# The softmax's division taken out of the attended rows and carried as a factor into the layer norm

## The chip, the cores and the metric

The kernel runs on the 8 cores of one Trainium2 chip. Every core gets the whole input, rolled so that its own two of the sixteen samples come first, computes what needs all samples for itself, and writes the two samples it owns. The cores exchange nothing. The time is device microseconds of the slowest core. Within a core, TensorE (PE) multiplies and writes PSUM, VectorE (DVE) and ScalarE (ACT) read PSUM and work elementwise, GpSimd (POOL) works on SBUF alone, and SyncE (SP) starts DMAs. Each engine works through its own queue in order, and the queues meet at semaphores.

## The reference

A sample is 512 rows of 128. Four layers run one after the other, each followed by a residual and a layer norm without weights:

```
x = _layernorm(x + L0(x, adj, ...))      # eight Euler steps of a graph diffusion
x = _layernorm(x + L1(x, adj, ...))      # graph convolution, two batch norms over all samples
x = _layernorm(x + L2(x, adj, ...))      # causal attention, mask added from adj
x = _layernorm(x + L3(x, adj, ...))      # two graph products, then LSTMs over windows of 1 to 4 rows
```

The change lies in the third line:

```
qkv = x @ Wqkv ; q, k, v = split(qkv)
scores = q @ k^T / sqrt(128) + adj ; scores above the diagonal = -1e30
attn = softmax(scores) ; y = attn @ v ; return y @ Wo
_layernorm(x): m = mean(x) ; v = var(x) ; return (x - m) / sqrt(v + 1e-05)
```

With e = exp(scores - max) and s = the sum of e over a row, the attended row is (e @ v @ Wo) / s.

## The kernel before

The kernel is written engine by engine: five functions in one block (`sp`, `pool`, `act`, `dve`, `pe`), each with its instructions in the order in which they run. No planner orders anything; the order is the order of the lines, and what crosses engines is a `wait_ge` on a named semaphore.

The first two layers take the span up to about 417 us. From the second layer norm on, a core works on its own two samples b = 0 and 1 (`OWN`), each of four tiles of 128 rows (`NT`), and each with four PSUM banks, `ps[:, 4 * b + 0..3, :]`. The third layer goes like this:

- The second layer norm leaves x2 in `x2s` (DVE, `half_stats` L1276 to 1288 and `normalised` L1290 to 1294, in halves of two tiles; GpSimd's `power`, L471 to 475, makes the inverse root). TensorE turns x2, multiplies it by the folded query and key matrix, makes the scores, and multiplies x2 by the folded value and output matrix (`values`), whose result ScalarE copies to `vs`.
- DVE adds the mask and finds the row maxima (L1325); ScalarE takes the exponentials in place (L754), and its accumulator leaves each row's sum in `es`. Semaphore `a_p` counts these.
- TensorE turns the exponentials (`turn_weights`), DVE and ScalarE copy them to `pT`, and DVE takes `rs = 1 / es` (L1336). DVE then makes the low parts `Tl` of the turned adjacency (`third_matrix_low`).
- TensorE multiplies the exponentials by `vs` into bank 4b+3: 10 products of 128x128 for each sample, since the causal half is skipped (L1871). It signals `a_pv` once a sample.
- DVE's `attended` (L1345) reads that bank, scales by `rs` and adds x2 into `yb`. `attended_stats` takes the statistics from `yb` and adds epsilon into `ve2`; GpSimd makes `rstd2`; `third_input` writes the normalised rows into `xn`.
- ScalarE rounds `xn` to `x3h` (L517), DVE's `third_low` takes the rest, `x3l` (L836 through `sub`).

DVE's order around the change is

```
attended(0)
attended_stats(0)
attended(1)
third_input(0)
attended_stats(1)
third_low(0)
third_input(1)
third_low(1)
```

On TensorE the attention's products are followed by four preloads of bias rows into banks 4b+1 and 4b+2 (L1891, L1892), and then by `adjacent` for sample 0 and 1: four pairs of products with the high part x3h (L1879, L1880; each tile waits for its semaphore `k_hi`), and then four with the low part (L1883), which wait for `k_lo`. Then come wg0 (L1902), wg1 (L1906), the second adjacency product and the LSTMs; each of these steps passes through ScalarE or DVE on its way to the next.

On GpSimd the powers of the second and of the third layer norm stand in one loop (`for n, out_v in enumerate((rstd, rstd2))`), and nothing else is queued between them. Constants: `ident` is the 128x128 identity in float32, `EPS` is 1e-5.

Of the kernel before, what the change touches and what calls it, by code (L numbers as in the profile page):

```python
# [28 lines left out]
ALU = mybir.AluOpType  # L29
AX = mybir.AxisListType  # L30

P = 128
B, N, D = 16, 512, 128
CORES = 8
OWN = B // CORES
NT = N // P
# [12 lines left out]
EPS = 1e-5  # L49
# [41 lines left out]
def build(nc, ins, out):  # L91
    ctx = ExitStack()
    with ctx:
# [6 lines left out]
        ps = ctx.enter_context(nc.psum_tensor("banks", [P, 8, 512], F32))  # L100
# [4 lines left out]
        xn = sb("xn", [P, NT, B, D])  # L105
        adjT = sb("adjT", [P, NT, N])
        ident = sb("ident", [P, P])
# [20 lines left out]
        stats2 = sb("stats2", [P, 2, 4, 6])  # L128
        mv2 = sb("mv2", [P, 2, 4, 2])
        ve2 = sb("ve2", [P, 2, 4])  # L130
# [175 lines left out]
        def rows4(v):  # L306

            return [v[:, k * P:(k + 1) * P] for k in range(4)]
# [130 lines left out]
        @block.gpsimd  # L439
        def _(pool):  # L440

            pool.memset(ident[:, :], 0.0).then_inc(s["c_ident"], 1)
            pool.memset(mhalf[:, :], -0.5).then_inc(s["c_const"], 1)
            for f, (a, z) in enumerate(FOLDS):
                pool.memset(fin[:, :, 0, 3 * f:3 * f + 1], float((z - a) * N)).then_inc(s["c_const"], 1)
            pool.wait_ge(s["c_ident"], 1)
            pool.affine_select(out=ident[:, :], in_=ident[:, :], compare_op=ALU.not_equal, fill=1.0, base=0,
                               pattern=[[-1, P]], channel_multiplier=1).then_inc(s["c_ident"], 1)
            pool.wait_ge(s["c_const"], 3)

            def inv_sqrt(out_v, ve_v, var_v, eps, s_in, n, s_ve, s_rs):

                e = mhalf[:, 0:ve_v.shape[-1]]
                pool.wait_ge(s_in, n)
                pool.nop(nofuse=True)
                pool.tensor_scalar(ve_v, var_v, eps, None, ALU.add).then_inc(s_ve, 1)
                pool.wait_ge(s_ve, n)
                pool.tensor_tensor(out_v, ve_v, e, ALU.pow).then_inc(s_rs, 1)


            pool.wait_ge(s["d_deg"], 3)
            pool.tensor_tensor(dg[:, 5, :], dg[:, 4, :], mhalf[:, 0:4], ALU.pow).then_inc(s["d_inv"], 1)


            for g in range(GROUPS):
                for t in range(NT):
                    inv_sqrt(zrs[:, t, :], zve[:, t, :], zmv[:, t, :, 1], EPS,
                             s["ln_ag"], 4 * g + t + 1, s["ln_ve"], s["ln_rs"])


            def power(out_v, ve_v, s_ve, n, s_rs):  # L471

                pool.wait_ge(s_ve, n)
                pool.tensor_tensor(out_v, ve_v, mhalf[:, 0:ve_v.shape[-1]], ALU.pow).then_inc(s_rs, 1)

            def batch_norm_scale(c):

                pool.wait_ge(s["bn_ve"], c + 1)
                pool.tensor_tensor(brs[:, c:c + 1], bve[:, c:c + 1], mhalf[:, 0:1], ALU.pow)\
                    .then_inc(s["bn_rs"], 1)  # L480

            for h in range(HT):
                batch_norm_scale(h)


            pool.wait_ge(s["ld_adjm"], 16)
            for t in range(NT):
                blk = adjm[:, t, t * P:(t + 1) * P]
                pool.affine_select(out=blk, in_=blk, compare_op=ALU.is_ge, fill=NEG, base=0,
                                   pattern=[[-1, P]], channel_multiplier=1).then_inc(s["a_msk"], 1)  # L490

            batch_norm_scale(HT)


            for n, out_v in enumerate((rstd, rstd2)):
                for b in range(OWN):
                    for half in range(2):
                        at_ = slice(2 * half, 2 * half + 2)
                        power(out_v[:, b, at_], (ve, ve2)[n][:, b, at_], s["l_ve"], 2 * (OWN * n + b) + half + 1,
                              s["l_rs"])  # L500


            most = SKIPS - 1
            for b in range(OWN):
                power(zrs[:, b, 0:most], zve[:, b, 0:most], s["z_ve"], b + 1, s["z_rs"])
                pool.wait_ge(s["z_nb"], b + 1)
                for c in range(most):
                    pool.tensor_scalar(zc[:, b, c, :], zc[:, b, c, :], zrs[:, b, c:c + 1], znm[:, b, c:c + 1],
                                       ALU.mult, ALU.add).then_inc(s["z_ap"], 1)
            for b in range(OWN):  # L510
                power(zrs[:, b, most:], zve[:, b, most:], s["z_ve"], OWN + b + 1, s["z_rs"])
# [321 lines left out]
        def _(dve):  # L833
# [442 lines left out]
            def half_stats(tiles, st, m, v, n):  # L1276

                dve.nop(nofuse=True)
                for k in range(2):
                    ins_ = dve.bn_stats(st[:, k, :], tiles[k])  # L1280
                ins_.then_inc(s["l_st"], 1)
                dve.wait_ge(s["l_st"], n)
                dve.nop(nofuse=True)
                for k in range(2):
                    ins_ = dve.bn_aggr(m[:, k, :], st[:, k, :])
                ins_.then_inc(s["l_ag"], 1)
                dve.wait_ge(s["l_ag"], n)
                dve.tensor_scalar(v, m[:, :, 1], EPS, None, ALU.add).then_inc(s["l_ve"], 1)

            def normalised(dst, src, m, r, s_ap):  # L1290

                for k in range(2):
                    dve.tensor_scalar(dst[k], src[k], m[:, k, 0:1], r[:, k:k + 1], ALU.subtract, ALU.mult)\
                       .then_inc(s_ap, 1)
# [36 lines left out]
            for b in range(OWN):  # L1331
                dve.wait_ge(s["a_pt"], b + 1)
                dve.tensor_copy(pT[:, b, 1, :], ps[:, 4 * b + 1, :]).then_inc(s["a_ptv"], 1)
                if b == 0:
                    dve.tensor_copy(pT[:, b, 0, :], ps[:, 4 * b, :]).then_inc(s["a_ptv"], 1)
                dve.reciprocal(rs[:, b, :], es[:, b, :]).then_inc(s["a_ri"], 1)  # L1336
            for k in range(1, NT):
                third_matrix_low(k)

            def attended(b):  # L1340

                dve.wait_ge(s["a_ri"], b + 1)
                dve.wait_ge(s["a_pv"], b + 1)
                for k, row in enumerate(rows4(yb[:, b, :])):
                    dve.scalar_tensor_tensor(row, ps[:, 4 * b + 3, k * P:(k + 1) * P], rs[:, b, k:k + 1],  # L1345
                                             x2s[:, b, k * P:(k + 1) * P], ALU.mult, ALU.add).then_inc(s["a_y"], 1)

            def attended_stats(b):

                dve.wait_ge(s["a_y"], NT * (b + 1))  # L1350
                for half in range(2):
                    at_ = slice(2 * half, 2 * half + 2)
                    half_stats(rows4(yb[:, b, :])[at_], stats2[:, b, at_], mv2[:, b, at_], ve2[:, b, at_],
                               2 * (OWN + b) + half + 1)

            def third_input(b):

                for half in range(2):
                    at_ = slice(2 * half, 2 * half + 2)
                    dve.wait_ge(s["l_rs"], 2 * (OWN + b) + half + 1)  # L1360
                    normalised([xn[:, k, b, :] for k in range(NT)][at_], rows4(yb[:, b, :])[at_], mv2[:, b, at_],
                               rstd2[:, b, at_], s["a_x3"])

            def third_low(b):

                dve.wait_ge(s["k_hi"], NT * (b + 1))
                three = x3h[:, b, :].rearrange("p (t d) -> p t d", t=NT)
                sub(three, x3l[:, b, :].rearrange("p (t d) -> p t d", t=NT), batch(xn, b), "k_lo")

            attended(0)  # L1370
            attended_stats(0)
            attended(1)
            third_input(0)
            attended_stats(1)
            third_low(0)
            third_input(1)
            third_low(1)

# [156 lines left out]
        def _(pe):  # L1535
# [327 lines left out]
            for b in range(OWN):  # L1863
                pe.wait_ge(s["a_vs"], b + 1)
                pe.wait_ge(s["a_pts"], 2 * b + 1)
                pe.wait_ge(s["a_ptv"], 2 + b)
                for k in range(NT):
                    for j in range(k + 1):
                        bank, c = COLPACK[j]
                        c += (k - j) * P  # L1870
                        mm = pe.matmul(ps[:, 4 * b + 3, k * P:(k + 1) * P], pT[:, b, bank, c:c + P],  # L1871
                                       vs[:, b, j * P:(j + 1) * P], start=(j == 0), stop=(j == k))
                mm.then_inc(s["a_pv"], 1)

            def adjacent(dst, hi, lo, s_hi, s_lo, n, blocks=1):
# [189 lines left out]
```

## Time and profile before

| | |
|---|---|
| runs shown | 509.68, 509.19, 509.66 us; median 509.66 |
| profiled execution's own time | 509.6 us |
| its span on the slowest core (core 3) | 507.4 us |
| spans of the eight cores | 506.5 to 507.4 us |
| mean granted TensorE clock of the cores | 0.997 to 0.999 of full speed |
| busy: PE, DVE, ACT, POOL | 97%, 60%, 44%, 7% of the span |

The page of the profile counts an engine as busy from the first to the last moment of an instruction. Matmul records overlap, since the engine is pipelined: what a product costs is read from the distance between the starts of two of them, not from the length of one. All times inside the kernel are microseconds from the start of core 3's span.

### The profile page before, as it was taken

The numbers are of one execution on the slowest core, as the hardware profiler recorded it, in microseconds if no ns is written. First come the engines' busy times: TensorE is split into PE (matmuls) and PEld (weight loads), VectorE is DVE, ScalarE is ACT, GpSimd is POOL, SyncE is SP. The second block draws the span as 40 slices with busy tenths as digits, with TensorE's granted clock in tenths as the row PEclk, the third lists the DMA queues.
The fourth block names the chain that finished last, engine by engine and source line by source line (L and its number), as shares of the span: only waits on it lengthen the run. The fifth ranks groups of instructions, "written<-read, shape, count | busy, mean of one in ns | idle before, by whom it ended". The sixth has DMA issues, their size and how long they took to land.

```text
span 506.9 us, 6551 instructions; the slowest of 8 cores (506.5 to 507.4 us)
## 1 busy us (share of the span) xinstructions
PE 491.7 (97%) x2342; PEld 408.7 (81%) x2342; DVE 301.8 (60%) x819; ACT 223.5 (44%) x466; POOL 36.2 (7%) x67
## 2 busy tenths in 40 slices
PE   6999999999999999999999999999999999999995
PEld 5788999899899898898998987788875456777894
DVE  6868545454565454654545678666666457843575
ACT  6633222212162121432222414685558975366774
POOL 0000000000120000300001101100001002200003
PEclk9999999999999999999999999999999999999999
DMA  8403121101101122022000000014004000010001
GB/s 174 140 21 64 41 43 41 43 1 43 41 1 45 39 41 45 0 43 41 0 2 0 1 0 2 1 35 133 1 1 103 0 1 2 1 41 3 1 0 42
DMA packets 15344, 16.17 MB, mean 32 GB/s; under 512 B 1104, under 2 KB 10960, under 8 KB 15312
## 3 DMA queue, kind: packets, MB, share of 16 engines
q1 hardware_dynamic: 15312, 15.76, 13.4%
q8 instruction: 18, 0.29, 0.2%
q14 instruction: 14, 0.11, 0.1%
HBM read 14.70 MB, written 0.52 MB: 30 GB/s over the span
## 4 chain that ended last, share of the span: by engine, by line
PE 87%; DVE 6%; ACT 3%; issue 1%; DMA 1%; POOL 1%; SPq 0%; POOLq 0%; DVEq 0%; ACTq 0%
PE banks L1542 16%; PE banks L1543 16%; PE banks L1544 16%; PE banks L1784 5%; PE banks L1674 5%; PE banks L1676 5%; PE banks L1675 5%; PE banks L1571 4%; PE banks L1939 3%; ACT wide L805 2%; PE banks L1537 1%; DMA adj_rows<-in_adj 1%; PE banks L1824 1%; PE banks L1883 1%; PE banks L1983 1%
## 5 line engine op out<-in xcount | busy, mean ns | idle before, releaser
L1544 PE MATMUL banks<-Eh,Vl 128*128 128x384 f32 x192 | 64.3, 335 | 0.0
L1542 PE MATMUL banks<-Eh,Vh 128*128 128x384 f32 x192 | 64.3, 335 | 0.0
L1543 PE MATMUL banks<-El,Vh 128*128 128x384 f32 x192 | 64.2, 335 | 0.0
L1544 PE MATMUL banks<-Mh,xl 128*128 128x512 f32 x128 | 50.1, 391 | 0.0
L1542 PE MATMUL banks<-Mh,xh 128*128 128x512 f32 x128 | 50.1, 391 | 0.0
L1543 PE MATMUL banks<-Ml,xh 128*128 128x512 f32 x128 | 50.0, 391 | 0.0
L1020 DVE TENSOR_TENSOR S<-banks,Cb 128x256 f32<-128x256 f32 x64 | 27.1, 423 | 37.3 <-PE banks L1544 37.3
L517 ACT ACTIVATE S2h<-S 128x512 fp32r<-128x512 f32 (+1 forms) x19 | 10.7, 565 | 80.5 <-DVE xn L1022 80.5
L579 ACT ACTIVATE xn<-xn,znm,zrs 128x128 f32<-128x128 f32 x64 | 26.4, 484 | 34.6 <-DVE znm L995 34.6
L517 ACT ACTIVATE Vh<-banks 128x512 fp32r<-128x512 f32 x32 | 19.2, 599 | 45.5 <-PE banks L1544 45.5
L836 DVE TENSOR_TENSOR Vl<-banks,Vh 128x512 fp32r<-128x512 f32 x32 | 22.1, 691 | 27.7 <-ACT Vh L517 27.7
L1542 PEld LDWEIGHTS banks<-Eh,Vh 128*128 128x128 f32 x192 | 36.1, 188 | 0.6
L1543 PEld LDWEIGHTS banks<-El,Vh 128*128 128x128 f32 x192 | 36.0, 188 | 0.6
L1544 PEld LDWEIGHTS banks<-Eh,Vl 128*128 128x128 f32 x192 | 36.0, 188 | 0.0
L805 ACT ACTIVATE wide<-banks,lbias 128x128 f32<-128x128 f32 (+3 forms) x72 | 26.0, 424 | 7.5 <-PE banks L1983 6.3
L1784 PE MATMUL banks<-r,kept 128*128 128x512 f32 x64 | 27.7, 593 | 0.8 <-ACT r L717 0.8
L1544 PEld LDWEIGHTS banks<-Mh,xl 128*128 128x128 f32 x128 | 24.0, 188 | 5.1
L1543 PEld LDWEIGHTS banks<-Ml,xh 128*128 128x128 f32 x128 | 24.0, 188 | 4.7
L1542 PEld LDWEIGHTS banks<-Mh,xh 128*128 128x128 f32 x128 | 24.0, 188 | 4.6
L517 ACT ACTIVATE leaph<-tsum 128x512 fp32r<-128x512 f32 x16 | 10.1, 632 | 35.9 <-DVE tsum L1041 35.9
L704 ACT ACTIVATE y<-banks,kept 128x512 f32<-128x512 f32 x32 | 20.5, 685 | 11.6 <-PE banks L1544 10.4
L1542 PE MATMUL banks<-Ah,x1h 128*128 128x512 f32 x64 | 25.2, 394 | 0.1
(266 smaller groups left out, 1064.8 us busy)
## 6 DMA issues: line engine op xcount, KB each, us to landing
xs<-in_x SPq DMA_DIRECT2D x16, 256.0 KB, 2.9
xsT<-in_xT SPq DMA_DIRECT2D x16, 256.0 KB, 4.5
LW<-in_lw SPq DMA_DIRECT2D x4, 512.0 KB, 7.6
adj_rows<-in_adj SPq DMA_DIRECT2D x4, 256.0 KB, 4.9
adjT<-in_adjT SPq DMA_DIRECT2D x1, 1024.0 KB, 10.2
adjm<-in_adj SPq DMA_DIRECT2D x1, 1024.0 KB, 6.8
spare<-xn SPq DMA_DIRECT2D x16, 32.0 KB, 1.8
early<-in_later SPq DMA_DIRECT2D x1, 384.0 KB, 9.4
```

The costliest lines, as they stand in the source:

```text
L517: act.activation(dst, src, ACT.Copy, **kw).then_inc(s[name], 1)
L579: ins_ = act.activation(row, row, ACT.Identity, scale=zrs[:, t, b:b + 1], bias=znm[:, t, b:b + 1])
L805: act.activation(ga[:, u, gt, 0:n], gate(u, gt, p, st), ACT.Tanh if gt == 2 else ACT.Sigmoid, bias=lbias[:, p, gt:gt + 1]).then_inc(lstm[" ...
L836: dve.tensor_tensor(lo, full, hi.bitcast(F32), ALU.subtract).then_inc(s[name], 1)
L1020: dve.tensor_tensor(S12[:, t, :, u, :], ps[:, bank, D:3 * D].rearrange("p (j d) -> p j d", j=2), Cb[:, t, D:3 * D].rearrange("p (j d) -> p ...
L1542: pe.matmul(dst, lh, rh, start=(k == 0), stop=False)
L1543: pe.matmul(dst, lh, rl, start=False, stop=False)
L1544: mm = pe.matmul(dst, ll, rh, start=False, stop=(k == len(pairs) - 1))
L1674: pe.matmul(dst, mh, sh[:, k, :], start=(k == 0), stop=False)
L1675: pe.matmul(dst, mh, sl[:, k, :], start=False, stop=False)
L1676: mm = pe.matmul(dst, ml, sh[:, k, :], start=False, stop=(k == NT - 1))
L1784: mm = pe.matmul(ps[:, 2 + u, :], w2t[:, h, :], r1[:, u, h, :], start=(h == 0), stop=(h == HT - 1))
```

## The change

The layer norm of x2 + o / s, with s a number for each row, equals that of s x2 + o with epsilon times s squared. After the change the attended rows stay undivided. GpSimd multiplies x2 by `es` into `yb`, tile by tile, after `a_p` (`weighted_rows`, put into its queue ahead of the third norm's powers). TensorE adds `yb` to the attended product with one further product per tile, ident times `yb`, in the same accumulation; each waits for its tile by `a_y`. `rs` now holds `EPS * es * es`, and DVE adds it to the variance where it added `EPS`. `attended` is gone; the statistics and the normalisation read the bank instead of `yb`, and the order on DVE is by halves.

```diff
--- before.py
+++ after.py
@@ -492,7 +492,19 @@
             batch_norm_scale(HT)
 
 
+            def weighted_rows(b):
+
+
+                pool.wait_ge(s["a_p"], NT * (b + 1))
+                for k in range(NT):
+                    cols_ = slice(k * P, (k + 1) * P)
+                    pool.tensor_scalar(yb[:, b, cols_], x2s[:, b, cols_], es[:, b, k:k + 1], None, ALU.mult)\
+                        .then_inc(s["a_y"], 1)
+
             for n, out_v in enumerate((rstd, rstd2)):
+                if n:
+                    for b in range(OWN):
+                        weighted_rows(b)
                 for b in range(OWN):
                     for half in range(2):
                         at_ = slice(2 * half, 2 * half + 2)
@@ -1333,32 +1345,40 @@
                 dve.tensor_copy(pT[:, b, 1, :], ps[:, 4 * b + 1, :]).then_inc(s["a_ptv"], 1)
                 if b == 0:
                     dve.tensor_copy(pT[:, b, 0, :], ps[:, 4 * b, :]).then_inc(s["a_ptv"], 1)
-                dve.reciprocal(rs[:, b, :], es[:, b, :]).then_inc(s["a_ri"], 1)
+                dve.scalar_tensor_tensor(rs[:, b, :], es[:, b, :], EPS, es[:, b, :], ALU.mult, ALU.mult)\
+                   .then_inc(s["a_ri"], 1)
             for k in range(1, NT):
                 third_matrix_low(k)
 
-            def attended(b):
-
+            def attended_rows(b):
+
+                return rows4(ps[:, 4 * b + 3, :])
+
+            def attended_stats(b, half):
+
+
+                at_ = slice(2 * half, 2 * half + 2)
+                n = 2 * (OWN + b) + half + 1
+                dve.wait_ge(s["a_pv"], b + 1)
                 dve.wait_ge(s["a_ri"], b + 1)
-                dve.wait_ge(s["a_pv"], b + 1)
-                for k, row in enumerate(rows4(yb[:, b, :])):
-                    dve.scalar_tensor_tensor(row, ps[:, 4 * b + 3, k * P:(k + 1) * P], rs[:, b, k:k + 1],
-                                             x2s[:, b, k * P:(k + 1) * P], ALU.mult, ALU.add).then_inc(s["a_y"], 1)
-
-            def attended_stats(b):
-
-                dve.wait_ge(s["a_y"], NT * (b + 1))
-                for half in range(2):
-                    at_ = slice(2 * half, 2 * half + 2)
-                    half_stats(rows4(yb[:, b, :])[at_], stats2[:, b, at_], mv2[:, b, at_], ve2[:, b, at_],
-                               2 * (OWN + b) + half + 1)
+                dve.nop(nofuse=True)
+                for k in range(2 * half, 2 * half + 2):
+                    ins_ = dve.bn_stats(stats2[:, b, k, :], attended_rows(b)[k])
+                ins_.then_inc(s["l_st"], 1)
+                dve.wait_ge(s["l_st"], n)
+                dve.nop(nofuse=True)
+                for k in range(2 * half, 2 * half + 2):
+                    ins_ = dve.bn_aggr(mv2[:, b, k, :], stats2[:, b, k, :])
+                ins_.then_inc(s["l_ag"], 1)
+                dve.wait_ge(s["l_ag"], n)
+                dve.tensor_tensor(ve2[:, b, at_], mv2[:, b, at_, 1], rs[:, b, at_], ALU.add).then_inc(s["l_ve"], 1)
 
             def third_input(b):
 
                 for half in range(2):
                     at_ = slice(2 * half, 2 * half + 2)
                     dve.wait_ge(s["l_rs"], 2 * (OWN + b) + half + 1)
-                    normalised([xn[:, k, b, :] for k in range(NT)][at_], rows4(yb[:, b, :])[at_], mv2[:, b, at_],
+                    normalised([xn[:, k, b, :] for k in range(NT)][at_], attended_rows(b)[at_], mv2[:, b, at_],
                                rstd2[:, b, at_], s["a_x3"])
 
             def third_low(b):
@@ -1367,12 +1387,12 @@
                 three = x3h[:, b, :].rearrange("p (t d) -> p t d", t=NT)
                 sub(three, x3l[:, b, :].rearrange("p (t d) -> p t d", t=NT), batch(xn, b), "k_lo")
 
-            attended(0)
-            attended_stats(0)
-            attended(1)
+            attended_stats(0, 0)
+            attended_stats(0, 1)
             third_input(0)
-            attended_stats(1)
+            attended_stats(1, 0)
             third_low(0)
+            attended_stats(1, 1)
             third_input(1)
             third_low(1)
 
@@ -1868,8 +1888,11 @@
                     for j in range(k + 1):
                         bank, c = COLPACK[j]
                         c += (k - j) * P
-                        mm = pe.matmul(ps[:, 4 * b + 3, k * P:(k + 1) * P], pT[:, b, bank, c:c + P],
-                                       vs[:, b, j * P:(j + 1) * P], start=(j == 0), stop=(j == k))
+                        pe.matmul(ps[:, 4 * b + 3, k * P:(k + 1) * P], pT[:, b, bank, c:c + P],
+                                  vs[:, b, j * P:(j + 1) * P], start=(j == 0), stop=False)
+                    pe.wait_ge(s["a_y"], NT * b + k + 1)
+                    mm = pe.matmul(ps[:, 4 * b + 3, k * P:(k + 1) * P], ident[:, :], yb[:, b, k * P:(k + 1) * P],
+                                   start=False, stop=True)
                 mm.then_inc(s["a_pv"], 1)
 
             def adjacent(dst, hi, lo, s_hi, s_lo, n, blocks=1):
```

## Rows read from the trace of the kernel before

**Rows 1.** The page's chain that ended last: shares of the span by engine.

```profile
PE 87%; DVE 6%; ACT 3%; issue 1%; DMA 1%; POOL 1%; SPq 0%; POOLq 0%; DVEq 0%; ACTq 0%
```

**Rows 2.** The chain in order of time: start us, us, what.

```profile
434.55 1.48 DVE Tl L836 x3
...
436.25 1.13 DVE yb L1345 x4
...
443.40 0.60 DVE x3l L836
...
444.05 1.20 PE banks L1883 x4
```

**Rows 3.** Timeline, TensorE, 433 to 448: start us, us, line, out<-in, count.

```profile
433.57 4.63 PE L1871 MATMUL banks<-vs,wide 128*128 128x128 f32 x40
...
438.04 1.02 PE L1891 MATMUL banks<-Bm,ident 128*128 128x512 f32 x2
...
441.23 0.64 PE L1879 MATMUL banks<-Th,x3h 128*128 128x512 f32 x1
...
443.09 0.39 PE L1880 MATMUL banks<-Tl,x3h 128*128 128x512 f32 x1
...
444.05 1.20 PE L1883 MATMUL banks<-Th,x3l 128*128 128x512 f32 x4 [0.57 <-DVE x3l L836]
...
445.08 0.39 PE L1879 MATMUL banks<-Th,x3h 128*128 128x512 f32 x1
...
446.90 1.08 PE L1883 MATMUL banks<-Th,x3l 128*128 128x512 f32 x4
...
447.81 1.97 PE L1902 MATMUL banks<-a,kept 128*128 128x512 f32 x4
```

**Rows 4.** Timeline, VectorE, third layer norm, 439 to 446.

```profile
439.36 1.13 DVE L1345 SCALAR_TENSOR_TENSOR yb<-banks,rs,low 128x128 f32<-128x128 f32 x4
...
440.40 1.11 DVE L1293 TENSOR_SCALAR xn<-yb,mv,rstd 128x128 f32<-128x128 f32 x4
...
443.31 0.68 DVE L836 TENSOR_TENSOR x3l<-xn,x3h 128x512 fp32r<-128x512 f32 x1
...
443.91 1.27 DVE L1293 TENSOR_SCALAR xn<-yb,mv,rstd 128x128 f32<-128x128 f32 x4
...
445.56 0.69 DVE L836 TENSOR_TENSOR x3l<-xn,x3h 128x512 fp32r<-128x512 f32 x1 [0.38 <-ACT x3h L517]
```

**Rows 5.** Timeline, TensorE: identity products of second_input, transposes of the exponentials.

```profile
413.62 0.59 PE L1757 MATMUL banks<-xn,ident 128*128 128x256 f32 x2
...
414.05 0.61 PE L1760 MATMUL banks<-ident,kept 128*128 128x128 f32 x4
...
432.48 1.25 PE L1537 MATMUL banks<-ident,wide 128*128 128x128 f32 x10
```

**Rows 6.** Timeline, VectorE, second layer norm of sample 0, read from PSUM.

```profile
417.81 0.50 DVE L1280 BATCH_NORM_STATS2 stats<-banks 128x6 f32<-128x128 f32 x2 [0.57 <-PE banks L1799]
...
418.69 0.17 DVE L1288 TENSOR_SCALAR ve<-mv 128x2 f32<-128x2 f32 x1
...
421.28 0.48 DVE L1280 BATCH_NORM_STATS2 stats<-banks 128x6 f32<-128x128 f32 x2
```

**Rows 7.** Timeline, ScalarE: last exponentials of both samples, rounding of sample 0.

```profile
429.17 0.39 ACT L754 ACTIVATE wide<-wide,nmx 128x128 f32<-128x128 f32 x1
...
432.05 0.39 ACT L754 ACTIVATE wide<-wide,nmx 128x128 f32<-128x128 f32 x1
...
440.77 1.08 ACT L517 ACTIVATE x3h<-xn 128x128 fp32r<-128x128 f32 x4 [5.61 <-DVE xn L1293]
```

**Rows 8.** GpSimd: one line's durations ns (min/median/max), then powers in its timeline.

```profile
L508 POOL TENSOR_SCALAR spare<-spare,zrs,znm x6: 443/448/613, 495.9 to 503.5; 128x128 f32<-128x128 f32 x6
...
438.59 0.69 POOL L474 TENSOR_TENSOR rstd<-ve,mhalf 128x2 f32<-128x2 f32 x1 [14.54 <-DVE ve L1288]
...
443.48 1.07 POOL L474 TENSOR_TENSOR rstd<-ve,mhalf 128x2 f32<-128x2 f32 x1 [0.25 <-DVE ve L1288]
```

## The prediction

> **What bounds the kernel now.** I read the chain of waits first, then TensorE's rows against time in the stretch that the diff touches, then VectorE's, ScalarE's and GpSimd's rows there. In the chain the reader is to see how little of the span is not TensorE: 87% is PE and 6% DVE [rows 1]. So the question is in which of the two the changed stretch lies. From about 434 us to 444 us it lies on VectorE: the last of the third matrix's low parts, then the scalar_tensor_tensor that scales the attended rows and adds x2, then two statistics passes and the low part x3l of batch 0, and at 444.05 us the chain passes back to TensorE and stays there [rows 2].
>
> TensorE's own rows show why that is deceptive [rows 3]. It runs from 433.57 without a pause through the 40 attention records, the preloads of Bm and bg1r and the eight high-part records of batch 0; the last of these starts at 443.09. Then it stands still for x3l. Records of this adjacency product start 0.2275 us apart (12 of them from 445.08 to 447.81). The next should have started at 443.32 and started at 444.05, 0.73 late; the first four low-part records then take 1.03 (444.05 to 445.08) where the four of batch 1 take 0.91 (446.90 to 447.81), 0.12 more lost in the restart. The long VectorE chain thus costs TensorE 0.85 us, and no more can be won by shortening it. All else that TensorE has to do before 447.81 is its own work, in order.
>
> **The change part by part.**
>
> *TensorE gains eight identity products.* A float32 product of the source is two records: the 10 products per batch of the attention are 40 records for two batches [rows 3], and in second_input one product against ident of 256 columns is recorded twice, two be2c products four times [rows 5]. Transposes are the exception, 10 for 10 [rows 5]. The new products are plain float32 products of 128x128, so 8 become 16 records. The 40 like them take 438.04 - 433.57 = 4.47 us, 0.112 each; the 10 transposes, which have four waits among them, take 0.109 each (432.48 to 433.57) [rows 3, 5]. 16 x 0.112 = 1.79 us (1.74 at 0.109). They stand in TensorE's queue before the preloads, and no idle time lies between 433.57 and 443.32, so none of it is hidden.
>
> *The eight waits for a_y.* If the row is there, the nearest case is the transposes' waits: nothing. If each broke the run as the restart at 444.05 did, 8 x 0.12 = 0.96. A wait can't gain. I take nothing, since those waits stand between products of the same shape on the same engine.
>
> *GpSimd gains eight tensor_scalar of 128x128* (x2 times the exponents' sum, both in SBUF). Nearest are the six tensor_scalar of the last layer norm: 443 ns at least, 448 in the middle, 613 at most [rows 8]; above that I set as a bound the 1.07 that the last power took instead of 0.69 beside VectorE's work [rows 8]. I take 0.45. The sums of batch 0 are there when its last exponential (429.17, 0.39) has left its accumulator, about 429.8, those of batch 1 at about 432.65 [rows 7]. Rows: 429.8 to 431.6 and 432.65 to 434.45. TensorE wants the first row of batch 0 at 433.57 + 2 x 0.112 = 433.8, that of batch 1 at 433.57 + 30 x 0.112 = 436.9 and its last at 439.6. Hidden, with over 2 us to spare at both batches. GpSimd's queue has next the powers of the third norm, first wanted after 437, so nobody queues behind the rows.
>
> The trace shows GpSimd stretched beside VectorE: the power of 443.48 took 1.07 while x3l and the normalisation ran [rows 4, 8]. The Trainium skill (SBUF — State Buffer, Who interferes with whom) says that a VectorE instruction with two inputs in SBUF and a GpSimd one that reads SBUF don't share the port but block each other for a whole instruction. By that, batch 1's rows could stand behind the three subtractions Tl. At worst all four then begin at 436.3, where these end [rows 2], and land at 436.75, 437.2, 437.65 and 438.1, against a need at 436.9, 437.6, 438.5 and 439.6: the sum stays, and only the first rival's chance rises.
>
> *VectorE loses* eight scalar_tensor_tensor (1.13 per batch, [rows 2, 4]); the reciprocal becomes one small scalar_tensor_tensor and the add of epsilon one small tensor_tensor, each about the 0.17 of the old epsilon row [rows 6], at most twice that. Statistics and normalisation now read PSUM; the second layer norm did just that, and two halves of statistics and normalisation took 421.28 - 417.81 = 3.47 [rows 6]. Its start is now set by TensorE: batch 0's 28 records end at 433.57 + 27 x 0.112 + 0.275 = 436.9, where VectorE comes free at 436.3. So: 437.0 + 3.47 = 440.45 for batch 0's xn; the next half of statistics takes 1.05 (418.69 + 0.17 - 417.81); ScalarE's copies end 0.34 after the last xn (440.77 + 1.08 against 441.51), so they are past; x3l 0.68. The low part of batch 0 stands at 442.2, 1.8 earlier than the 443.99 of before [rows 4].
>
> *What is late next.* TensorE reaches the low part at 441.23 + 1.79 + 8 x 0.2275 = 444.85, so x3l waits for it by 2.6 us. For batch 1, a whole norm after 442.2, the copy and x3l give at most 442.2 + 3.47 + 0.34 + 0.69 = 446.7, against TensorE's need at 444.85 + 12 x 0.2275 = 447.6. The 0.85 of idle is gone and TensorE is the bound of the whole stretch.
>
> *Sum.* + 1.79 - 0.85 = + 0.94 us at the point where the first wg0 product starts (447.81 before, 448.75 after). From there the work is a relay of TensorE, ScalarE and VectorE started by that product, so the delay is passed to the end. The profiled execution took 509.6 (span 507.4), its fellow of the runs shown 509.66 in the middle: no difference that matters. 509.6 + 0.94 = 510.5. Own range: 1.74 - 0.85 = + 0.9 to 1.79 + 0.96 - 0.85 = + 1.9.
>
> **Rivals.**
>
> *The weighted rows come too late* (the slower side). TensorE then stands at a_y with the preloads and both adjacency products queued behind. It decides where the eight rows, from 429.8, miss 439.6: above 9.8 / 8 = 1.22 us each. At 1.6 the last lands at 442.6, 3.0 late: 513.5. For it: GpSimd was stretched once, by the port. Against: 613 ns is the longest of six rows of this kind [rows 8], half of what it takes.
>
> *The identity products are one record each*, as the transposes are. Then + 0.89 - 0.85 = + 0.04: 509.6. For it: ident stands on one side in both. Against: the products with ident in second_input are two records [rows 5].
>
> *TensorE hides the products and the freed wait is the whole effect*: - 0.85, 508.7. For it: the chain of waits runs over VectorE until 444 [rows 2]. Against: TensorE's records have no gap in which 16 more could stand [rows 3]. It would still be under 0.2%.
>
> **How the numbers follow.** A measurement of this kernel can tell 0.2%, 1.02 us, from no change; the line on the slow side is 510.68. My forecast is 0.17% above, just short of it. Chances: forecast 0.80, rows late 0.07, single records 0.07, products hidden 0.06. Of the forecast's 0.80 I put 0.48 under the line and 0.32 over it, since the unknown waits can only add and the three runs of before lie 0.5 apart. Same: 0.48 + 0.07 + 0.02 = 0.57; slower: 0.32 + 0.07 = 0.39; faster: 0.04, the hidden case with the luck of a run. The range 509.4 to 511.3 takes in the single records and most of the waits' cost, and leaves out the late rows, the hidden products and the far ends.
>
> **What would show it.** 56 records at the attention's line and the new one, 16 of them against ident, 0.11 apart, and preloads that start about 1.8 later after the attention's first record. No idle time of TensorE before the low parts of batch 0; x3l done over 2 us before them. GpSimd's eight rows near 0.45 and done before 435. From the attention's first record to the first wg0 product 15.2 us where it was 14.24. Wrong would be: a wait of TensorE for GpSimd, 8 records instead of 16, or a TensorE that still waits for x3l.

## The result and the profile after

The changed kernel takes 510.85 us (median of 13 runs) against 509.66 us (13 runs): ratio 1.0023, 95% interval 1.0015 to 1.0031. It is slower by 0.23%, 1.2 us. One of the 13 runs of each kernel was slow, with the cores of one die at a lower granted clock (550.23 and 573.66 us); ratios of times and spans of cores are compared without such runs.

| | before | after |
|---|---|---|
| median time | 509.66 us | 510.85 us |
| span of the slowest core in the profiled execution | 507.4 us (core 3) | 509.1 us (core 7) |
| spans of the eight cores | 506.5 to 507.4 us | 507.4 to 509.1 us |
| first record of the attention to first wg0 product, all cores | 14.24 to 14.28 us | 15.16 to 15.19 us |
| from there to the end of the span, all cores | 59.49 to 59.65 us | 59.54 to 59.93 us |

The last two rows are differences of starts, read on each core by itself: the attention's first record (`vs,wide`), the first wg0 product (`a,kept`) and the span. On the slowest core of before they are 433.57 and 447.81 [rows 3].

TensorE's timeline of the changed kernel, core 7, abridged (start us, us, engine, line, out<-in, count):

```profile
434.31 0.39 PE L1891 MATMUL banks<-vs,wide 128*128 128x128 f32 x2
434.54 0.39 PE L1894 MATMUL banks<-yb,ident 128*128 128x128 f32 x2
...
440.34 0.39 PE L1894 MATMUL banks<-yb,ident 128*128 128x128 f32 x2
440.57 1.02 PE L1914 MATMUL banks<-Bm,ident 128*128 128x512 f32 x2
...
445.63 0.40 PE L1903 MATMUL banks<-Tl,x3h 128*128 128x512 f32 x1
445.86 1.07 PE L1906 MATMUL banks<-Th,x3l 128*128 128x512 f32 x4
446.77 0.39 PE L1902 MATMUL banks<-Th,x3h 128*128 128x512 f32 x1
...
448.58 1.08 PE L1906 MATMUL banks<-Th,x3l 128*128 128x512 f32 x4
449.50 1.97 PE L1925 MATMUL banks<-a,kept 128*128 128x512 f32 x4
```

Every tile's products are followed by a pair of records against ident. From 434.31 to the first preload at 440.57 there are 56 records in 6.26 us, 0.112 each; before, it was 4.47 us for 40 [rows 3]. The low part of sample 0 (the prediction's batch 0) starts 0.23 us after the last record of the high part, where 0.96 lay between these starts before [rows 3], and its four records take 0.91 us instead of 1.03.

The instructions that touch `yb`, grouped (durations in ns: least, middle, most; first and last start):

```profile
L1894 PE MATMUL banks<-yb,ident x16: 275/275/275, 434.5 to 440.5; 128*128 128x128 f32 x16
...
L501 POOL TENSOR_SCALAR yb<-low,es x8: 597/602/614, 430.5 to 435.1; 128x128 f32<-128x128 f32 x8
```

There are sixteen records for eight products, and rows of 0.60 us on GpSimd. VectorE's and GpSimd's timelines, abridged:

```profile
433.37 2.34 POOL L501 TENSOR_SCALAR yb<-low,es 128x128 f32<-128x128 f32 x4 [0.51 <-ACT wide L766]
433.73 0.15 DVE L1348 SCALAR_TENSOR_TENSOR rs<-es 128x4 f32<-128x4 f32 x1
...
435.12 0.37 DVE L1348 SCALAR_TENSOR_TENSOR rs<-es 128x4 f32<-128x4 f32 x1
...
437.74 0.68 DVE L1366 BATCH_NORM_STATS2 stats<-banks 128x6 f32<-128x128 f32 x2 [0.45 <-PE banks L1894]
...
442.36 0.69 DVE L848 TENSOR_TENSOR x3l<-xn,x3h 128x512 fp32r<-128x512 f32 x1
```

VectorE now waits for TensorE before its first statistics, and sample 0's x3l is done at 443.05, 2.8 us before TensorE takes it at 445.86. The chain of waits shows the exchange: before, VectorE held it from 434 to 444 us [rows 2]; now every piece of it in this stretch is TensorE's (start us, us, what).

```profile
434.48 0.22 PE banks L1891 x2
434.70 0.22 PE banks L1894 x2
...
440.73 0.86 PE banks L1914 x2
...
446.02 0.91 PE banks L1906 x4
```

### The profile page after: what moved, and what is told of

The parts are those of the page before. It is cut to its first block, busy times and chain, and to the rows that moved or that the text cites. A ratio compares the mean times of both kernels' runs of the same rounds, so it can differ in the third digit from the quotient of the medians.

```text
span 509.1 us, 6583 instructions; the slowest of 8 cores (507.4 to 509.1 us)
## 1 busy us (share of the span) xinstructions
PE 493.5 (97%) x2358; PEld 411.0 (81%) x2358; DVE 300.5 (59%) x811; ACT 223.8 (44%) x466; POOL 41.0 (8%) x75
## 4 chain that ended last, share of the span: by engine, by line
PE 89%; DVE 5%; ACT 3%; issue 1%; POOL 1%; DMA 1%; POOLq 0%; DVEq 0%; SPq 0%; ACTq 0%
PE banks L1562 16%; PE banks L1563 16%; PE banks L1564 16%; PE banks L1804 5%; PE banks L1694 5%; PE banks L1696 5%; PE banks L1695 5%; PE banks L1591 4%; PE banks L1962 3%; ACT wide L817 2%; PE banks L1557 2%; PE banks L1891 1%; PE banks L1844 1%; DMA adj_rows<-in_adj 1%; PE banks L1903 1%
```

## The experiments

My theory was the prediction's: TensorE's queue is full from the attention to the first wg0 product, so each record added there costs its whole time, and the shorter chain on VectorE can win the 0.85 us of idle and nothing more. The rivals: GpSimd's rows or the reads of PSUM are what costs; the shorter chain did earn something; or something outside the stretch pays as well. This is what all kernels gave; the first three columns are from the profiled execution, over its eight cores.

| kernel | start of the attention | stretch to wg0 | behind it | ratio of times, 95% interval |
|---|---|---|---|---|
| before | 432.62 to 433.57 | 14.24 to 14.28 | 59.49 to 59.65 | |
| before against itself | 432.80 to 434.38 | 14.24 to 14.29 | 59.51 to 59.66 | 1.0002 (0.9993 to 1.0011) |
| changed, first timing | 432.66 to 434.31 | 15.16 to 15.19 | 59.54 to 59.93 | 1.0023 (1.0015 to 1.0031) |
| changed, second | 433.17 to 434.50 | 15.16 to 15.19 | 59.46 to 59.65 | 1.0031 (1.0021 to 1.0042) |
| changed, third | 432.86 to 433.79 | 15.16 to 15.19 | 59.50 to 59.62 | 1.0023 (1.0014 to 1.0033) |
| no identity products | 432.99 to 435.22 | 13.37 to 13.40 | 59.53 to 59.64 | 0.9983 (0.9974 to 0.9992) |
| products alone | 433.03 to 433.78 | 15.16 to 15.19 | 59.53 to 59.90 | 1.0019 (1.0009 to 1.0029) |
| products alone, again | 433.05 to 436.72 | 15.16 to 15.19 | 59.49 to 59.59 | 1.0037 (1.0023 to 1.0050) |
| order alone | 432.92 to 433.49 | 14.01 to 14.03 | 59.50 to 59.62 | 0.9998 (0.9990 to 1.0007) |
| rows alone | 433.00 to 434.94 | 14.38 to 14.43 | 59.57 to 59.63 | 1.0002 (0.9994 to 1.0011) |
| rows left out | 432.83 to 434.02 | 15.16 to 15.18 | 59.50 to 59.67 | 1.0030 (1.0019 to 1.0040) |
| rows twice | 432.94 to 433.95 | 16.57 to 16.63 | 59.50 to 59.64 | 1.0050 (1.0036 to 1.0063) |
| tiles and order | 433.19 to 433.76 | 13.36 to 13.39 | 59.71 to 59.85 | 0.9985 (0.9976 to 0.9993) |

The stretch is the same on all cores of a kernel to 0.06 us, so it tells far more than the whole times do, whose intervals are 0.8 to 1.4 us wide.

**The identity products taken out.**

```diff
-                        pe.matmul(ps[:, 4 * b + 3, ...], pT[...], vs[...], start=(j == 0), stop=False)
-                    pe.wait_ge(s["a_y"], NT * b + k + 1)
-                    mm = pe.matmul(ps[:, 4 * b + 3, ...], ident[:, :], yb[...], start=False, stop=True)
+                        mm = pe.matmul(ps[:, 4 * b + 3, ...], pT[...], vs[...], start=(j == 0), stop=(j == k))
```

> The changed kernel without the eight identity products and their waits, so x2 is not added to the attended rows; GpSimd still makes its rows. My theory (the 16 records are the whole price, and VectorE's shorter chain only removes TensorE's 0.85 us of idle): stretch 14.24 - 0.85 = 13.4 us, time 0.85 us under the kernel before, 1.8 under the changed one. Rival (the price comes from GpSimd's rows at the shared port or from VectorE reading PSUM): the time stays about 0.9 us over the kernel before.

Measured: 13.37 to 13.40, and 0.9983. TensorE's timeline of this kernel's slowest core (core 4):

```profile
435.22 4.63 PE L1891 MATMUL banks<-vs,wide 128*128 128x128 f32 x40
439.68 1.02 PE L1911 MATMUL banks<-Bm,ident 128*128 128x512 f32 x2
...
444.74 0.39 PE L1900 MATMUL banks<-Tl,x3h 128*128 128x512 f32 x1
444.97 1.08 PE L1903 MATMUL banks<-Th,x3l 128*128 128x512 f32 x4
...
448.61 0.59 PE L1922 MATMUL banks<-a,kept 128*128 128x512 f32 x1
```

This kernel leaves x2 out of the attended rows, and keeps all else of the change, GpSimd's rows and the reads of PSUM included. Its stretch is 0.86 us shorter than before: the idle time ahead of the low part is gone (444.74 to 444.97 is the usual distance), and nothing has come in its place. The whole price is the records, 15.18 - 13.39 = 1.79 us.

**The products alone, on the kernel before.**

```diff
                                        vs[:, b, j * P:(j + 1) * P], start=(j == 0), stop=(j == k))
-                mm.then_inc(s["a_pv"], 1)
+                    if k == NT - 1:
+                        mm.then_inc(s["a_pv"], 1)
+                    pe.matmul(ps[:, 0, 0:P], ident[:, :], adjT[:, 0, 0:P], start=True, stop=True)
```

> The kernel before with eight products of ident with an unused 128x128 block into a free bank, one after each tile's attention products; all else as before. My theory: TensorE is full either way, so the idle 0.85 us vanishes here too: stretch 15.2 us, +0.95 us, the same as the changed kernel; VectorE's 1.8 us shorter chain bought nothing. Rival: the shorter chain bought 0.85 us in the changed kernel, and without it the products cost their full 1.8 us: stretch 16.0, +1.8 us.

Measured: 15.16 to 15.19, to 0.03 us the changed kernel's. Three rows of its timeline (core 3):

```profile
433.78 0.39 PE L1871 MATMUL banks<-vs,wide 128*128 128x128 f32 x2
...
440.04 1.02 PE L1893 MATMUL banks<-Bm,ident 128*128 128x512 f32 x2
...
448.95 1.98 PE L1904 MATMUL banks<-a,kept 128*128 128x512 f32 x4
```

Here VectorE works as before the change, with its long chain, and the stretch is the same as with the short one. So within the change the shorter chain bought nothing: the added records alone fill the idle time that it would have saved.

**The order alone.**

```diff
-            attended_stats(1)
-            third_low(0)
+            attended_stats(1, 0)
+            third_low(0)
+            attended_stats(1, 1)
             third_input(1)
...
+                    if b == 0 and n == 2:
+                        third_matrix_low(0)
```

> The kernel before with VectorE's queue reordered and nothing added: the low part of sample 0 goes between the two halves of sample 1's statistics, as in the changed kernel, and one subtraction Tl moves into an earlier wait for scores. My theory: x3l of sample 0 ends near 442.8 instead of 444.0, ahead of TensorE's need at 443.3, but x3h of sample 1 then comes up to 0.5 late for TensorE: stretch 13.4 to 13.9 us, 0.3 to 0.85 us under the kernel before. Rival: the idle only moves from the low part of sample 0 to the high part of sample 1: stretch 14.2, no change.

Measured: 14.01 to 14.03, 0.23 us won and not the 0.3 to 0.85 that I expected; in the whole time this can't be told from nothing. TensorE's timeline (core 0):

```profile
433.46 4.63 PE L1874 MATMUL banks<-vs,wide 128*128 128x128 f32 x40
...
443.21 1.09 PE L1886 MATMUL banks<-Th,x3l 128*128 128x512 f32 x4
444.54 0.50 PE L1882 MATMUL banks<-Th,x3h 128*128 128x512 f32 x1 [0.23 <-ACT x3h L517]
...
447.48 1.97 PE L1905 MATMUL banks<-a,kept 128*128 128x512 f32 x4
```

The low part of sample 0 comes without a wait; then TensorE waits for the high part of sample 1, whose statistics were pushed back: it starts at 444.54, 0.42 later than the low part's four records (0.91 us from 443.21) would have let it. The rival was nearer than I: most of the idle time moved on. To win both, VectorE would have to be through earlier with what stands ahead of both.

**GpSimd's rows alone, on the kernel before.**

```diff
+                    pool.tensor_scalar(zs[:, b, cols_], x2s[:, b, cols_], es[:, b, k:k + 1], None, ALU.mult)\
+                        .then_inc(s["m_sig"], 1)
...
+                    pool.wait_ge(s["m_sig"], 1 + OWN * NT)
```

> The kernel before plus GpSimd's eight rows, written to a buffer that nobody reads. My theory: the rows are free: stretch 14.25 us, ratio 1.000. Rival, from the three kernels with rows, whose timings lay 0.2 to 0.6 us over what their stretch explains: the rows cost something outside the stretch, 0.2 to 0.6 us, ratio 1.0004 to 1.0012.

Measured: 14.38 to 14.43. I expected the rows to be free; they cost 0.15 us here, where VectorE is still on the path. VectorE's subtractions Tl, first in the kernel before (core 3):

```profile
434.46 1.86 DVE L836 TENSOR_TENSOR Tl<-adjT,Th 128x512 fp32r<-128x512 f32 x3
```

and then in the kernel with the rows (core 4), with GpSimd's rows of sample 1 above them:

```profile
434.00 2.35 POOL L501 TENSOR_SCALAR low<-low,es 128x128 f32<-128x128 f32 x4 [0.51 <-ACT wide L767]
...
435.84 2.02 DVE L849 TENSOR_TENSOR Tl<-adjT,Th 128x512 fp32r<-128x512 f32 x3
```

The three take 0.16 us longer, beginning at 435.84 while the last of the rows runs to 436.35. The Trainium skill (SBUF — State Buffer, Who interferes with whom) says that a VectorE instruction with two inputs in SBUF contends with a GpSimd instruction that reads SBUF. The trace agrees as far as a delay goes, but 0.16 is less than the 0.51 for which that row still ran, so a block for a whole instruction, as the prediction put it, is not shown.

**The rows left out of the changed kernel.**

```diff
-                    pe.wait_ge(s["a_y"], NT * b + k + 1)
-                    mm = pe.matmul(ps[:, 4 * b + 3, ...], ident[:, :], yb[:, b, ...
+                    mm = pe.matmul(ps[:, 4 * b + 3, ...], ident[:, :], x2s[:, b, ...
```

> The changed kernel without GpSimd's rows: the identity products add x2 itself instead of x2 times the sum, without waits. My theory: stretch 15.18 us and +0.93 us over the kernel before, ratio 1.0018, since the rows are free. Rival (rows cost outside the stretch): the same stretch, and a time 0.2 to 0.6 us under that of the changed kernel.

Measured: 15.16 to 15.18, with 1.0030. The stretch is the changed kernel's to 0.02 us, so in it the rows and the eight waits cost nothing. What the rows delay is VectorE, which has time to spare there. Its second small scalar_tensor_tensor takes 0.15 us here (core 7), against 0.37 beside the last rows in the changed kernel above:

```profile
434.83 0.15 DVE L1336 SCALAR_TENSOR_TENSOR rs<-es 128x4 f32<-128x4 f32 x1
```

The first, at 433.73, took 0.15 although it too ran beside a row, so not every such pair delays VectorE. The whole time is no shorter than the changed kernel's, against the rival.

**Every row made twice.**

```diff
+                    for again in range(2):
+                        if again:
+                            pool.wait_ge(s["a_y"], 2 * (NT * b + k) + again)
                         pool.tensor_scalar(yb[...], x2s[...], es[:, b, k:k + 1], None, ALU.mult)...
```

> The changed kernel with each of GpSimd's rows made twice, one after the other. By the prediction's deadline (eight rows from 429.8 must be there at 439.6, 1.22 us each): two at 0.60 and two short waits make 1.36 each, the last lands at 440.7, 1.1 us late, and TensorE waits at the last tiles of sample 1: stretch 16.3 us, 2.0 us over the kernel before. If lateness is not what makes rows dear but disturbance of VectorE, the stretch stays at 15.2 and TensorE has no wait for GpSimd.

Measured: 16.57 to 16.63 and 1.0050, 2.5 us. The stretch is 0.3 us longer than I expected. GpSimd's sixteen instructions and TensorE's waits (core 0):

```profile
430.14 11.13 POOL L504 TENSOR_SCALAR yb<-low,es 128x128 f32<-128x128 f32 x16 [5.71 <-ACT wide L769]
...
437.08 0.39 PE L1894 MATMUL banks<-vs,wide 128*128 128x128 f32 x2
437.48 0.49 PE L1897 MATMUL banks<-yb,ident 128*128 128x128 f32 x2
...
438.75 0.49 PE L1897 MATMUL banks<-yb,ident 128*128 128x128 f32 x2 [0.34 <-POOL yb L504]
...
441.32 0.49 PE L1897 MATMUL banks<-yb,ident 128*128 128x128 f32 x2
```

A pair of instructions takes 1.39 us (11.13 / 8), not my 1.36, which makes 0.25 us over eight. That is over the prediction's deadline of 1.22, and TensorE waits at all four tiles of sample 1, as the first rival had it: about 0.18 us at the first (437.08 to 437.48 for two records, which without a wait take 0.22), 0.50 at the second. Rows of 0.60 us stay under half of the deadline.

**Tiles and order: a kernel that is faster than both.** Since the stretch without the products is 13.39, I tried to reach that with the arithmetic of before.

```diff
-                        mm = pe.matmul(ps[:, 4 * b + 3, k * P:(k + 1) * P], pT[...], vs[...], ...)
-                mm.then_inc(s["a_pv"], 1)
+                        mm = pe.matmul(ps[:, 4 * b + 3 * (k < 2), k * P:(k + 1) * P], pT[...], vs[...], ...)
+                    if k % 2:
+                        mm.then_inc(s["a_pv"], 1)
...
+            attended(0, 0)
+            attended_stats(0, 0)
+            attended(0, 1)
+            attended_stats(0, 1)
+            attended(1, 0)
+            attended(1, 1)
             third_input(0)
+            attended_stats(1, 0)
             third_low(0)
+            attended_stats(1, 1)
             third_input(1)
```

> The kernel before, with nothing added to TensorE: tiles 2 and 3 of the attended rows go to the sample's first bank, so VectorE starts on tiles 0 and 1 before TensorE is through with the sample; the low part of sample 0 goes between the halves of sample 1's statistics; two subtractions Tl move into waits of VectorE. My theory (TensorE's queue is the floor, 13.39 us without idle): x3l of sample 0 ends near 441.8 against a need at 443.3 and x3h of sample 1 is there in time, so TensorE never waits: stretch 13.4 us, 0.85 us under the kernel before, ratio 0.9983. Rival: as in the run with the order alone the idle moves on to sample 1: stretch 14.0, ratio 0.9995.

Measured: 13.36 to 13.39, ratio 0.9985 (0.9976 to 0.9993), 0.8 us under the kernel before and, by the ratios, 1.9 to 2.4 us under the changed one; its stretch is 1.79 shorter than that one's. Its slowest core (core 4):

```profile
435.23 0.60 DVE L1346 SCALAR_TENSOR_TENSOR yb<-banks,rs,low 128x128 f32<-128x128 f32 x2
...
441.56 0.69 DVE L836 TENSOR_TENSOR x3l<-xn,x3h 128x512 fp32r<-128x512 f32 x1
...
443.28 0.39 PE L1885 MATMUL banks<-Tl,x3h 128*128 128x512 f32 x1
443.50 1.07 PE L1888 MATMUL banks<-Th,x3l 128*128 128x512 f32 x4
444.41 0.39 PE L1884 MATMUL banks<-Th,x3h 128*128 128x512 f32 x1
...
447.14 1.97 PE L1907 MATMUL banks<-a,kept 128*128 128x512 f32 x4
```

VectorE starts on the first tiles at 435.23, while TensorE is at the later ones, and x3l ends 1.2 us before its use. Of the 0.87 won, 0.18 on the mean of the cores is lost again behind wg0 (59.71 to 59.85 there). The trace shows where: counted from the first wg0 product, TensorE's rows start within 0.03 us of those of before until 46 us, in the LSTMs; there one VectorE subtraction starts late, on all eight cores, first in the kernel before (core 3) and then here (core 4):

```profile
494.11 0.62 DVE L1439 TENSOR_TENSOR zl<-H,zh 128x256 fp32r<-128x256 f32 x1
...
493.66 0.63 DVE L1443 TENSOR_TENSOR zl<-H,zh 128x256 fp32r<-128x256 f32 x1 [0.17 <-issue]
```

"issue" means that the profile shows nothing that the engine waited for; why it pauses there stays open.

**The rest of the time.** Three repetitions, and the kernel before against itself, asked whether the whole time holds more than the stretch.

> The changed kernel once more, beside the runs of the others. My theory: TensorE's queue alone decides. The stretch from the attention's first record to the first wg0 product grew from 14.24 to 15.19 us, and nothing outside it changes: +0.95 us, ratio 1.0019. Rival: something outside the stretch adds to it as well (the first timing gave 1.0023, +1.2): then +1.2 us or more again, and the parts before the attention or behind wg0 longer than before's on most cores.

> The changed kernel a third time, to see whether its whole time exceeds its stretch (14.25 to 15.17 us, 0.92 us, ratio 1.0018). My theory, the stretch is all: 1.0018 within the interval, and the profiled core's start and its part behind wg0 as before's. Rival, something more that the profile of the stretch lacks: 1.0025 to 1.0031 again, 0.35 to 0.65 us more.

> The kernel before with eight products into a free bank again; its stretch equals the changed kernel's (15.17 us). If the stretch is all, it and the changed kernel take the same time, ratio 1.0018 for both; if the changed kernel carries 0.35 to 0.65 us more, the two differ by that.

> The kernel before against itself, as a measure of what such a comparison can tell. Both theories: ratio 1.0000 with an interval that holds it; if it comes out off by 0.0005 or more, the excess of the changed kernel's timings over its stretch is the spread of the start.

The stretch alone gives 0.92 / 509.7 = 1.0018. The changed kernel came out at 1.0023, 1.0031 and 1.0023, the kernel with the products alone at 1.0019 and 1.0037, the one with the rows left out at 1.0030. So the two that were repeated are not told apart from each other, and two timings of one and the same kernel lie up to 0.0018 apart, with intervals that only just overlap. The kernel before against itself came out at 1.0002: this one comparison did not show an offset of 0.0005 or more, which would have put the excess down to chance by itself.

In the profiled executions little outside the stretch differs. The first product of Mh with Mnl, near the start of the program, begins at 12.70 to 16.83 us, core by core; from there to the attention it is 419.85 to 420.00 us on every core of every kernel in the table, and behind wg0 the table shows two single cores that are 0.3 longer (59.90 and 59.93) and the pause just told. What varies is the start, and it is settled by then. The cores of the second run with the products alone show it plainly (span and clock of two of them):

```profile
core 0: 507.9 us, clock 0.998
...
core 3: 511.4 us, clock 0.997
```

Core 3 begins its attention at 436.72 and the others between 433.05 and 433.77; the stretch of 15.16 and the 59.52 behind it are everyone's to 0.07 us. Its lateness is there by 16.83 us, where the others start the same product at 13.13 to 13.86. Its VectorE had waited for rows of the adjacency matrix to land; the last of these four instructions starts on the other cores at 7.86 to 8.88 us:

```profile
8.44 0.49 DVE L868 TENSOR_SCALAR Mn<-adj_rows,early 128x512 f32<-128x512 f32 x1 [2.22 <-DMA adj_rows<-in_adj]
...
10.24 0.49 DVE L868 TENSOR_SCALAR Mn<-adj_rows,early 128x512 f32<-128x512 f32 x1 [0.92 <-DMA adj_rows<-in_adj]
...
16.83 1.99 PE L1571 MATMUL banks<-Mh,Mnl 128*128 128x512 f32 x8
```

One late core makes the time of the whole program. One profile stands for each kernel, but every run's record has the spans of all eight cores, and their mean depends less on the latest one. Over all cores and runs that mean is longer than before's by 1.05 and 0.98 us in the two repetitions of the changed kernel, by 0.85 and 0.97 with the products alone and by 1.04 with the rows left out; my estimate of the 95% interval from the spread of the runs is 0.08 to 0.12 on either side. The stretch explains 0.92 of it. So the 0.35 to 0.65 us more of the rival are not on the average core; 0.1 may be, which these numbers don't settle. That the rest of the excess of the whole times, 0.0005 to 0.0013 in most of them, is the latest core's start fits this, and is argued and not shown run by run.

## Why the prediction came out as it did

The time, 510.85, lies in the range and 0.35 over the 510.5; the likeliest class, within 0.2%, was missed by 0.03%, and slower had 0.39. The mechanism held: full price for the records, minus the idle time. That the whole time still fell into the range has some luck in it: the room above the forecast was meant for waits, which cost nothing, and was used by 0.25 us and more that no term of the sum explains.

The steps that held, with their numbers:

- Sixteen records at 0.112: 56 in 6.26 us, 1.79 more than before, and the whole of it paid, as the kernel without them shows.
- The waits for `a_y`: nothing, as the kernel without waits shows.
- The idle time of 0.85 us: 0.86 in the kernel without products.
- The sum: 15.2 us forecast for the stretch, 15.16 to 15.19 measured.
- What is late next: x3l ahead of its use by 2.6 forecast, 2.8 measured, so TensorE is the bound. The 2.6 came from a slip: 444.85 counts eight even steps from 441.23, but the first of them is 0.47 (441.23 to 441.70 on TensorE's timeline). From the prediction's own 443.32 the need is 445.11, and 2.9 to spare.

The steps that missed:

- GpSimd's rows were put at 0.45, from the rows with two operations [rows 8]; with one operation they took 0.60, close to the 613 ns that were the most there.
- I counted the rows as hidden: I asked whether VectorE would delay them, and not whether they would delay VectorE. They cost it 0.15 to 0.22, which shows only where VectorE is on the path.
- The sum at wg0, 0.94, is less than the 1.2 of the whole time. I had set it on the profiled execution's 509.6 and rounded down, to 510.5; on the median, 509.66, it gives 510.60, only 0.08 under the line of 510.68. That is inside what the starts of eight cores move, so the chances of the two classes should have stood nearer to even.

The rivals: single records fell with the count of 16. Hidden products fell with the two kernels that add or remove them. Late rows did not occur at 0.60, but the mechanism is real: at 1.39, above the 1.22 where the prediction let it decide, TensorE waits. Nothing between 0.60 and 1.39 was run.

## What to carry to other kernels

Time won on a helping engine is worth at most the idle time that the bounding engine has just behind it, 0.85 us here. Read it from the gap between the starts of that engine's records before paying for the gain with work on that engine itself, 1.79 us here. Count a product by its records in the trace, not by its lines in the source: eight products of float32 were sixteen records. The same idle time was to be had by handing over tiles earlier and reordering, which adds nothing to the engine that is full. And when a change is near the noise of the whole time, compare the length of its stage core by core.

## What the runs showed of the hardware that I had not expected

GpSimd's tensor_scalar of 128x128 with one multiplication took 0.60 us, while the one with a multiplication and an addition in the same kernel's last norm took 0.44 to 0.62, mostly 0.45. Which of their differences makes it I don't know. And a single core of eight began its attention 3 us late in one run, for loads that landed late in the first 11 us; the 419.9 us between made none of it good.
